# Moving weight and dense loads, and cutting up two VectorE splits, in an interaction-network kernel

**Trace summary.** One profiled execution on the slowest core, in us unless ns is written; L12 is line 12 of the kernel. 1 busy time (PEld: TensorE's weight loads), 2 busy tenths in 40 slices (PEclk: granted clock), 3 DMA queues, 4 the chain that ended last, 5 costly groups with the idle time before them and its releaser, 6 DMA issues.

```text
span 893.3 us, 14038 instructions
## 1 busy us (share of the span) xinstructions
PE 863.4 (97%) x3574; PEld 654.1 (73%) x3574; DVE 780.1 (87%) x2345; ACT 666.4 (75%) x2224; POOL 691.9 (77%) x384
## 2 busy tenths in 40 slices
PE   4699899999999999999999999999999999999998
PEld 2477677777777777777777777777777777777784
DVE  7689988888989888899988888998888988988883
ACT  6477687778787777778787777778777778777783
POOL 6228989997687999999667999998776678666782
PEclk9999999999999999999999999999999999999999
DMA  7312332122222321222222122332211222222000
GB/s 208 115 41 71 81 82 79 49 50 67 76 77 80 81 61 43 69 74 79 77 77 72 44 56 74 80 82 80 77 43 47 66 78 77 78 77 66 12 1 0
DMA packets 49198, 61.42 MB, mean 69 GB/s; under 512 B 11589, under 2 KB 23649, under 8 KB 49122
## 3 DMA queue, kind: packets, MB, share of 16 engines
q1 hardware_dynamic: 45410, 58.66, 23.4%
q0 software_dynamic: 3712, 1.91, 1.5%
HBM read 56.46 MB, written 4.07 MB: 68 GB/s over the span
## 4 chain that ended last, share of the span: by engine, by line
PE 91%; DVE 4%; POOL 2%; issue 1%; DMA 1%; ACT 1%; DVEq 0%
PE y_ps L471 25%; PE y_ps L473 25%; PE y_ps L472 25%; PE cur_ps L401 13%; POOL rows L332 2%; DVE scaled L820 2%; PE cur_ps L404 1%; PE y_ps L514 1%; DMA rows<-tbl,ids_all 1%; DVE z L719 1%; DVE sums L828 0%; PE y_ps L433 0%; PE a_ps L391 0%; DVE wt_dp L696 0%; DVE z L667 0%
## 5 line engine op out<-in xcount | busy, mean ns | idle before, releaser
L634 ACT ACTIVATE scaled<-y_ps,x 128x128 f32<-128x128 f32 x2048 | 586.4, 375 | 168.2 <-PE y_ps L473 164.8
L820 DVE SCALAR_TENSOR_TENSOR scaled<-y_ps,x,scaled 128x128 f32<-128x128 f32 x2048 | 564.9, 344 | 86.1 <-PE y_ps L473 80.3
L358 POOL TENSOR_TENSOR scaled<-scaled 128x2048 f32<-128x2048 f32 (+2 forms) x192 | 530.9, 2765 | 124.0 <-DVE scaled L820 93.1
L471 PE MATMUL y_ps<-f_hi,cur_hi 128*128 128x512 f32 x1024 | 453.0, 442 | 5.2 <-DVE scaled L820 3.5
L473 PE MATMUL y_ps<-f_hi,cur_lo 128*128 128x512 f32 x1024 | 400.5, 391 | 0.0
L472 PE MATMUL y_ps<-f_lo,cur_hi 128*128 128x512 f32 x1024 | 400.2, 391 | 0.0
L471 PEld LDWEIGHTS y_ps<-f_hi,cur_hi 128*128 128x128 f32 x1024 | 192.7, 188 | 74.7 <-DVE scaled L820 34.5
L472 PEld LDWEIGHTS y_ps<-f_lo,cur_hi 128*128 128x128 f32 x1024 | 192.8, 188 | 64.8 <-issue 29.8
L473 PEld LDWEIGHTS y_ps<-f_hi,cur_lo 128*128 128x128 f32 x1024 | 192.5, 188 | 41.4
L401 PE MATMUL cur_ps<-z,f 128*128 128x512 f32 x256 | 131.2, 595 | 1.4 <-DVE z L667 0.7
L332 POOL DMA_INDIRECT rows<-tbl,ids_next x96 | 91.7, 955 | 27.0 <-issue 18.1
(11 more groups left out here) (85 smaller groups left out, 222.0 us busy)
## 6 DMA issues: line engine op xcount, KB each, us to landing
b_rows<-xt_dram SPq DMA_DIRECT2D x248, 128.0 KB, 2.6
a_rows<-xt_dram SPq DMA_DIRECT2D x124, 64.0 KB, 1.9
b_rows<-xt_dram SPq DMA_DIRECT2D x124, 64.0 KB
xt_dram<-xt SPq DMA_DIRECT2D x62, 64.0 KB
rows<-tbl,ids_next POOLq DMA_INDIRECT x96
wt_sb<-wt SPq DMA_DIRECT2D x2, 512.0 KB, 5.3
scaled<-tbl SPq DMA_DIRECT2D x8, 112.0 KB
scaled<-tbl SPq DMA_DIRECT2D x4, 140.0 KB
```

The costliest lines, as they stand in the source:

```text
L358: nc.gpsimd.tensor_tensor(t[:, :, 0:half, :], t[:, :, 0:half, :], t[:, :, n - half:n, :], ALU.add).then_inc(pool_chain, 1)
L471: nc.tensor.matmul(bank, hi, f1_hi[:, cols], start=True, stop=False)
L634: mul = nc.scalar.mul(scaled[:, (u % 2) * J + j, row + r, :], y_ps[step % YB][:, r, :], x[:, u, j, h:h + 1])
L820: nc.vector.scalar_tensor_tensor(a, y_ps[step % YB][:, r, :], x[:, u, j, h:h + 1], a, ALU.mult, ALU.add).then_inc(macs, 1)
```

**Starting point.**

- time, median of 3 runs: 895.15 us
- profiled execution: its time, its span: 895.08 us, 893.3 us
- PE (TensorE matmul) busy: 863.4 us, 97%
- DVE (VectorE) busy: 780.1 us, 87%
- ACT (ScalarE) busy: 666.4 us, 75%
- POOL (GpSimd) busy: 691.9 us, 77%
- chain that ended last, by engine: PE 91%, DVE 4%, POOL 2%, issue 1%, DMA 1%, ACT 1%
- weight and dense loads (L284 to L290), issued: 14.29 to 28.72 us

**Task.**

```python
e = stack([tbl_f[ids[:, f]] for f in range(32)], axis=1)       # 512 x 32 x 32
prev, outs = e, []
for W in (filter_0, filter_1):                                 # two layers of 128 features
    z = einsum('bhd,bmd->bhmd', e, prev).reshape(b, h * m, d)
    prev = relu(einsum('bpd,pn->bnd', z, W[0]))
    outs.append(prev)
z = sum(concatenate(outs, axis=1), axis=-1)                    # 512 x 256
h = maximum(concatenate([z, dense_ctx], axis=1) @ W_top1 + b_top1, 0)
h = maximum(h @ W_top2 + b_top2, 0)
y = h @ W_top3                                                 # 512 x 1
```

**Modification.** Three things. The weight and dense loads are issued after `spread(1)` instead of ahead of it. The three subtractions of `rest_of_dense` go from unit 1 into units 2, 3 and 4, one in each, at the same step. The subtraction that makes `f1_lo` is made in two halves of 2,048 columns: the first at the old place, the second behind `add_z1(0, 0, 0)`, and TensorE waits for the second at step 4 of unit 0.

```diff
--- before.py
+++ after.py
@@ -278,17 +278,6 @@
             sp.dma_start(f0s[:, :], w1s).then_inc(f0_in, 16)
             sp.dma_start(f1_raw.rearrange("m (h n) -> m h n", n=FEATS),
                          f1.rearrange("(h m) n -> m h n", m=FEATS)).then_inc(f1_in, 16)
-            sp.wait_ge(dense_cleared, 2)
-            for g in range(REP):
-                part = slice(g * FIELDS, g * FIELDS + DENSE)
-                sp.dma_start(dense_raw[part, :], dense_t).then_inc(dense_in, 16)
-                sp.dma_start(wt1_d_raw[part, :], wt1[2 * P:2 * P + DENSE, :]).then_inc(dense_in, 16)
-            sp.dma_start(wt1_sb[:, :, :], wt1[0:2 * P, :].rearrange("(k p) n -> p k n", p=P)).then_inc(mlp_in, 16)
-            sp.dma_start(wt2_sb[:, :, :], wt2.rearrange("(k p) n -> p k n", p=P)).then_inc(mlp_in, 16)
-            sp.dma_start(wt3_sb[:, :], wt3).then_inc(mlp_in, 16)
-            sp.dma_start(bt1_sb[:, :], bt1).then_inc(mlp_in, 16)
-            sp.dma_start(bt2_sb[:, :], bt2).then_inc(mlp_in, 16)
-
             def spread(unit, first=False):
 
                 here, stored, copied, made, loads_done = [v if first else sp.to_reg(v) for v in (
@@ -320,6 +309,16 @@
                         sp.dma_start(b_rows[group, lo_c:hi_c, :], src).then_inc(b_loaded[part], 16)
 
             spread(1, first=True)
+            sp.wait_ge(dense_cleared, 2)
+            for g in range(REP):
+                part = slice(g * FIELDS, g * FIELDS + DENSE)
+                sp.dma_start(dense_raw[part, :], dense_t).then_inc(dense_in, 16)
+                sp.dma_start(wt1_d_raw[part, :], wt1[2 * P:2 * P + DENSE, :]).then_inc(dense_in, 16)
+            sp.dma_start(wt1_sb[:, :, :], wt1[0:2 * P, :].rearrange("(k p) n -> p k n", p=P)).then_inc(mlp_in, 16)
+            sp.dma_start(wt2_sb[:, :, :], wt2.rearrange("(k p) n -> p k n", p=P)).then_inc(mlp_in, 16)
+            sp.dma_start(wt3_sb[:, :], wt3).then_inc(mlp_in, 16)
+            sp.dma_start(bt1_sb[:, :], bt1).then_inc(mlp_in, 16)
+            sp.dma_start(bt2_sb[:, :], bt2).then_inc(mlp_in, 16)
             with sp.Fori(2, UNITS) as unit:
                 spread(unit)
             sp.wait_ge(row_copied, 1)
@@ -459,6 +458,8 @@
                             pe.wait_ge(hi_done, unit + 1)
                             pe.wait_ge(lo_done, unit + 1)
 
+                        if unit == 0 and q == SPT // 2:
+                            pe.wait_ge(f1_split, 2)
                         before = bank_before(step)
                         if OWNER[before % STEPS] == "V":
                             pe.wait_ge(macs, t * (UPT * MACS_PU) + (MAC0 + HB * steps_of("V", before)))
@@ -687,14 +688,14 @@
                                                cur_hi[:, parity, :].bitcast(f32), ALU.max,
                                                ALU.subtract).then_inc(lo_done, 1)
 
-            def rest_of_dense():
+            def rest_of_dense(n):
+                p_, raw, start, width = ((dense_p, dense_raw, 2 * FIELDS, 2 * FIELDS),
+                                         (wt1_dp, wt1_d_raw, FIELDS, FIELDS),
+                                         (wt1_dp, wt1_d_raw, 3 * FIELDS, FIELDS))[n]
                 dve.wait_ge(dense_parted, 2)
-                for p_, raw, start, width in ((dense_p, dense_raw, 2 * FIELDS, 2 * FIELDS),
-                                              (wt1_dp, wt1_d_raw, FIELDS, FIELDS),
-                                              (wt1_dp, wt1_d_raw, 3 * FIELDS, FIELDS)):
-                    part = slice(start, start + width)
-                    nc.vector.tensor_tensor(p_[part, :], raw[part, :], p_[part, :].bitcast(f32),
-                                            ALU.subtract).then_inc(dense_parted, 1)
+                part = slice(start, start + width)
+                nc.vector.tensor_tensor(p_[part, :], raw[part, :], p_[part, :].bitcast(f32),
+                                        ALU.subtract).then_inc(dense_parted, 1)
 
             def add_z1(unit, u, t):
                 flat = z1[:, :, :].rearrange("p j b -> p (j b)")
@@ -773,14 +774,20 @@
                     join(g - 1)
             join(len(PICKS) - 1)
 
+            def rest_of_f1(half):
+                cols = slice(half * FIELDS * FEATS // 2, (half + 1) * FIELDS * FEATS // 2)
+                nc.vector.tensor_tensor(f1_lo[:, cols], f1_raw[:, cols], f1_hi[:, cols].bitcast(f32),
+                                        ALU.subtract).then_inc(f1_split, 1)
+
             dve.wait_ge(f1_hi_done, 1)
             dve.wait_ge(sums_done, SUMS0)
-            nc.vector.tensor_tensor(f1_lo[:, :], f1_raw, f1_hi[:, :].bitcast(f32), ALU.subtract).then_inc(f1_split, 1)
+            rest_of_f1(0)
             for c in range(CHUNKS + 1):
                 first_product(c)
             lo5(0)
             lo(0, 0)
             add_z1(0, 0, 0)
+            rest_of_f1(1)
 
             def body(t, last):
                 for u in range(UPT):
@@ -797,8 +804,8 @@
                             product(unit + 1, AT_PRODUCT.index(q))
                         if look and q == AT_LO5:
                             lo5(unit + 1)
-                        if unit == 1 and q == AT_DENSE_REST:
-                            rest_of_dense()
+                        if 1 < unit < 5 and q == AT_DENSE_REST:
+                            rest_of_dense(unit - 2)
                         if look and q == AT_LO:
                             lo(unit + 1, (u + 1) % 2)
                         if look and q == AT_Z1:
```

**Effect.** Faster: a run takes 0.55% less time than it did.

The changed kernel takes 890.14 us (median of 6 runs, 888.33 to 891.85), the kernel before 895.03 us in the same comparison (894.42 to 895.63). The ratio is 0.9945, 95% interval 0.9928 to 0.9962: 4.9 us faster, within the predicted range and 1.0 us above the predicted 889.1 us.

What follows compares the result with a forecast made beforehand. TensorE was taken to bound the main loop (chain of waits 91% PE), with VectorE busy 87%. The sum was 895.15 - 2.8 + 0.2 - 4.8 + 1.3 = 889.05 us; predicted 889.1 us, between 886.8 and 891.8.

Steps and rivals of the forecast that it cites:

- The start: Before unit 0: without weight loads the last gather takes 2 to 3 us, first unit 2.8 us sooner, 0.2 us charged back.
- The stop in unit 1: Unit 1: three dense subtractions hold VectorE 5.17 us in a row, beyond its slack and six banks; 4.8 us lost.
- The halving of f1_lo: Start: whole, 4.41 us, it would hold VectorE to 33.95 us; halved, near 31.8; second half in unit 0 charged 0.2.
- The spread subtractions: One per unit, 2.36 and twice 1.39 us, each nearly fits VectorE's 3.4 us slack; 1.3 us of waits in all.
- the prediction's strongest case against itself: Gather stays slow, 0.2 us lost; subtractions cost full length plus 0.6 us each, 7.0 us: 897.5 us; chance of slower 0.03.

**Why the prediction was right.**

The changed kernel measured 4.9 us faster, and the main cause is the one forecast, VectorE no longer stopping TensorE in unit 1: that unit's period fell from 30.87 to 25.70 us, 5.2 us. (A unit's period is the time from one `cur_lo`, the remainder of layer 1's result that VectorE makes once a unit, to the next.) The start gave 2.0 and 2.4 us more in the two profiles of the changed kernel. Of this, 4.0 us in one and 1.8 us in the other were given back in units 2 to 4, where the prediction had allowed 1.3 us: that term was mis-sized. Another 0.3 and 1.5 us went behind unit 6. So it is in part luck that the forecast came within 1.0 us of the median: the waits in units 2 to 4 differ from run to run, and the execution in which they cost 4.0 us took 891.85 us, 2.8 us above the forecast.

**The stop in unit 1, predicted 4.8 us.** Right. Three dense subtractions (remainders of the dense features and their weights) in a row held VectorE for 5.17 us, six PSUM banks ran full, TensorE stood still for 3.52 us, and then its matmuls came every 0.43 us in place of 0.23 until 104.27 us. In the kernel before the granted clock had a mean of 0.72 of the full 2.4 GHz between 102 and 106 us; in the changed kernel, which doesn't stop there, it was 1.00.

```profile
101.34 0.80 PE L471 MATMUL y_ps<-f_hi,cur_hi 128*128 128x512 f32 x1 [3.52 <-DVE scaled L820]
```

```profile
101.34 0.80 PE y_ps L471
102.14 0.43 PE y_ps L472
102.57 0.43 PE y_ps L473
102.99 0.43 PE y_ps L471
103.42 0.43 PE y_ps L472
103.85 0.43 PE y_ps L473
104.27 0.27 PE y_ps L471
```

These lines are from the kernel before: TensorE's timeline with the idle time before the matmul in brackets, and the chain of work that ended last. A stop thus costs more than the wait itself: 3.5 us of wait and about 1.6 us of slow matmuls. The 5.17 us were themselves mostly waits: moved into unit 0, where GpSimd was idle, the same three subtractions took 0.68 us and 1.40 us for two, and the first two units lost 0.2 us in all.

**The start, predicted 2.8 us less 0.2.** Right in cause. With the weight and dense loads alone moved, the transfer of the last gather (GpSimd's fetch of the first rows) took 2.2 us in place of 5.6 and the kernel 892.8 us against 894.6; with only the 1 MB of weights moved the times were the same (2.2 us, 892.8 us against 895.4). The size was a little less than forecast. The prediction had ScalarE wait for VectorE's last join (of the rows that one-hot matmuls pick) instead of the gather; in the changed kernel's profile that join ended at 29.41 us and the gather landed at 30.02 us, so ScalarE still waited for the gather. How much of it a run shows varies: when the first unit's `cur_lo` started lay between 40.1 and 42.2 us in all kernels whose weights come late, at 43.1 and 44.2 us in the two profiles whose weights come early.

**The halving of f1_lo, said to be needed for it.** Wrong, and without consequence. The prediction held that the whole subtraction, which makes the remainder of `f1`, would keep VectorE from the first products and so eat the gain. Left whole, with all else as in the change, the kernel took 889.6 us, the same. In that run the first product waited for transposes of TensorE until 33.8 us, and the whole subtraction ended at 33.6. Where the gather landed earlier, at 29.2 us, the whole subtraction did delay the first product (33.31 us with the weights alone moved, against 33.03 us with halves and the dense subtractions in unit 0), yet `cur_lo` of the first unit came at 40.14 and 40.23 us.

**The spread subtractions, predicted to cost 1.3 us.** This step failed. It compared their length with VectorE's idle share, 3.4 us of a unit, and both sides of that were wrong. First, the idle time isn't at that step, step 27 of a unit's 32. Behind step 22 VectorE has `cur_lo`, the sum of layer 1 and soon the next products to make; behind the subtraction at 118.54 us it runs without a gap until 133.05 us, and TensorE waits for its products. A unit could hide 0.7 us there: 2.65 us cost 1.9, 1.76 us cost 1.0, 0.69 us cost nothing. That is less than the prediction's strongest case against itself, in which each costs TensorE its full length and 0.6 us more. Second, the length was taken as the work, and it is mostly a wait. The same instruction took 0.68 us in unit 0 while GpSimd was idle, 0.69 us at step 16 while GpSimd issued gathers, 2.65 us at step 27 and 4.22 us in the last unit, where it was issued 0.9 us into a GpSimd tree operation (one of the three additions by which it sums up scaled rows) of 4.6 us and ended 0.5 us behind that operation's end. The subtraction of equal size that has one operand in PSUM never waited; the groups of the changed kernel, kept apart by shape, show both, and the last line, from GpSimd's timeline of the same run, is the tree of three operations that the 2.65 us fell into:

```profile
L682 DVE TENSOR_TENSOR zp<-a_ps,zp 64x512 fp32r<-64x512 f32 x32 | 22.2, 694 | 1.6 <-ACT zp L538 0.7
L697 DVE TENSOR_TENSOR dense_p<-dense_raw,dense_p 64x512 fp32r<-64x512 f32 x1 | 2.7, 2652 | 0.0
```

```profile
113.52 8.81 POOL L357 TENSOR_TENSOR scaled<-scaled 128x2048 f32<-128x2048 f32 x3
```

The Trainium skill's page "SBUF — State Buffer", section "Who interferes with whom", states this rule: a VectorE instruction with two SBUF inputs contends with a GpSimd instruction that reads SBUF, and the one that comes second is blocked until the first is through. The traces agree: 2.65 and 4.22 us under trees, 0.68 us with GpSimd idle, 0.69 us beside its gathers, and always about 0.69 us with an operand in PSUM. GpSimd waits in its turn: its tree of three operations took 8.81 us around a subtraction at step 27, 8.4 us without one.

That the wait is the cost was shown in two ways. At step 27 of unit 2, a subtraction that happened to take 0.69 us left the period at 25.69 us, against 27.60 us with one of 2.65 us. And the instructions were moved, with nothing else changed: at step 16 of the same units the three took 0.69, 0.68 and 0.84 us, the periods that hold them stayed at 25.7 to 25.8 us, and the kernel took 888.6 us. The gain was smaller than the cost removed, since another instruction of this kind met the trees in their place: VectorE's addition of the previous unit's sums, up to 2.05 us, 0.5 us lost in each unit that had a long one. With that addition moved as well, from step 30 to step 18 in the units with gathers, the kernel took 884.6 us against 895.7, 1.2% faster than the kernel before and 5.5 us faster than the change by the medians.

**The last unit as a place for them.** The last unit makes no products for a next one, but it wasn't a place to hide the work. With the three subtractions at its steps 2, 5 and 8 the kernel took 893.4 us, with TensorE stopped for 2.7 us behind the 4.22 us subtraction; at its steps 13 to 15, with shorter ones, still 891.3 us, since VectorE's end decides when the last matmuls start: 1.5 us of wait, and a granted clock of 0.57 in the four microseconds that follow.

**What is open.** The six times of the first comparison fell near 888.7 and near 891.6 us; a second set of five lay between 889.6 and 890.6 us. Both the start and the waits differ between executions, and which of them made the two groups wasn't settled.

**What to carry to other kernels.**

Before moving an instruction into "idle" time, look at what its length is made of and at what stands next on its engine: here a VectorE operation of two SBUF operands was held until the GpSimd operation that it met had ended (0.7 us alone, up to 4.2 us), and an idle share over the whole span said nothing of the step where it was to stand. Put such operations where GpSimd is idle or issuing gathers, and then look for the next instruction of the same kind, which will meet the same operation. An operand in PSUM spares the wait too, as the subtraction of layer 1 shows in all its 32 executions, though moving an operand there was not tried. Large loads that are needed late are best issued behind the small transfers that something waits for: here that took the last gather's transfer from 5.6 to 2.2 us.

**What the hardware showed beyond that.**

- Removing a stop can lengthen waits elsewhere: in gathering units GpSimd had two trees of 9.2 us and six gathers of 1.25 us, 26 us in all, as long as a unit. In the kernel before, a GpSimd tree began 4.2 us ahead of `cur_lo` behind the stop of 5 us (118.06 and 122.29 us). With the dense subtractions in unit 0, and so no stop, it began 0.2 us ahead (113.45 and 113.64 us), and the additions of the sums in units 2 to 5, which the trees then met, took 2.0 us in place of the 0.7 to 1.2 us of the kernel before. That the missing stop put GpSimd behind is argued from these times.
- A wait of TensorE of 2.7 to 3.5 us was followed each time by matmuls at a lower granted clock (means of 0.50 to 0.79 over four microseconds behind the restart). The slow matmuls added 1.6 us to the wait of 3.52 us in the kernel before, and about 2.6 us to a wait of the same length in the kernel with only the loads moved.
